# Slot tables made in pieces inside the light stages, and roots one turn sooner in the first layer

**Profiler page.** The page is one execution under the profiler, slowest core; times in us unless marked ns, Lnnn a source line. Parts: engine busy times, 40 slices in busy tenths (PEclk is TensorE's granted clock), DMA queues, the critical chain, the costliest instruction groups (busy, mean ns, idle before and its releaser), DMA issues. The chain is left out here.

```text
span 2316.6 us, 27610 instructions
## 1 busy us (share of the span) xinstructions
PE 1524.3 (66%) x7560; PEld 1072.9 (46%) x7560; DVE 1207.9 (52%) x2798; ACT 909.1 (39%) x2322; POOL 1141.7 (49%) x1100
## 2 busy tenths in 40 slices
PE   3876010128888845777787779999979999533331
PEld 1442000114344414666666657777758777422221
DVE  5776611149999944444444423434445555554541
ACT  4995000006888852222222214444424444222221
POOL 1000135325887867777100017777127777167675
PEclk9998555557889886766766769999979999655555
DMA  6990211117888844322100016777746666599983
GB/s 177 329 425 23 35 17 18 18 42 230 268 267 266 266 138 129 41 41 39 22 14 14 15 41 176 185 187 189 183 115 220 211 206 206 205 317 320 324 317 123
DMA packets 191786, 368.37 MB, mean 159 GB/s; under 512 B 101855, under 2 KB 116070, under 8 KB 188072
## 3 DMA queue, kind: packets, MB, share of 16 engines
q1 hardware_dynamic: 134708, 333.40, 44.1%
q0 software_dynamic: 36768, 23.08, 6.9%
q10 hardware_dynamic: 20179, 10.35, 1.6%
HBM read 191.61 MB, written 212.40 MB: 174 GB/s over the span
## 5 line engine op out<-in xcount | busy, mean ns | idle before, releaser
L1758 POOL DMA_INDIRECT slot_s<-slot_rows,slot_from_i x392 | 395.8, 1010 | 467.2 <-POOLq L1745 348.4
L1907 PE MATMUL p_sums<-p_hot,slot_s 128*66 128x256 f32 x784 | 293.0, 462 | 123.2 <-DVE p_hot L1801 120.1
L1259 POOL DMA_INDIRECT slot_g<-node_floats,slot_node_i x198 | 251.6, 1271 | 124.3 <-issue 63.1
L2132 POOL DMA_INDIRECT out<-slot_g,slot_node_i x198 | 198.2, 1001 | 131.7 <-SPq L2049 67.0
L1856 ACT ACTIVATE p_turn<-p_sums 66x512 f32<-66x512 f32 x196 | 116.1, 593 | 366.3 <-PE p_sums L1908 365.5
L1908 PE MATMUL p_sums<-ident,slot_g 128*66 128x128 f32 x1176 | 258.4, 306 | 0.0
L1754 POOL DMA_INDIRECT slot_s<-node_floats,slot_src_i x196 | 191.4, 977 | 68.9 <-issue 59.4
L1908 PEld LDWEIGHTS p_sums<-ident,slot_g 128*66 128x66 f32 x1176 | 182.0, 160 | 88.5 <-issue 46.5
L1918 PEld LDWEIGHTS p_prod<-slot_slot_w,p_turn 66*128 66x128 f32 x1188 | 194.0, 224 | 48.2 <-issue 45.9
L2086 PE MATMUL fr_ps<-ident,slot_s 128*128 128x128 f32 x392 | 96.2, 428 | 180.5 <-ACT slot_s L2074 180.5
L1813 DVE TENSOR_TENSOR slot_g<-p_r,slot_share 128x128 f32<-128x128 f32 x297 | 86.7, 292 | 230.4 <-ACT p_r L1864 230.2
(11 more groups left out here) (436 smaller groups left out, 3127.0 us busy)
## 6 DMA issues: line engine op xcount, KB each, us to landing
p_z<-z_units SPq DMA_DIRECT2D x98, 512.0 KB, 5.4
z_units<-p_z SPq DMA_DIRECT2D x98, 512.0 KB, 3.3
node_floats<-zero SPq DMA_DIRECT2D x21, 1232.0 KB, 32.2
node_floats<-slot_s SPq DMA_DIRECT2D x49, 528.0 KB, 5.0
slot_s<-node_floats SPq DMA_DIRECT2D x49, 528.0 KB, 6.7
slot_s<-x_rows SPq DMA_DIRECT2D x49, 512.0 KB, 4.1
z_units<-ds_z SPq DMA_DIRECT2D x49, 512.0 KB
slot_s<-z_units SPq DMA_DIRECT2D x49, 512.0 KB, 5.3
```

The costliest lines, as they stand in the source:

```text
L1259: pool.indirect_dma_start(out=slots.g[:, n, :], out_offset=None, in_=net.rows[:, :], in_offset=bass.IndirectOffsetOnAxis(ap=slots.node_i[: ...
L1758: pool.indirect_dma_start(out=slots.s[:, t, 0:GW], out_offset=None, in_=table[:, :], in_offset=bass.IndirectOffsetOnAxis(ap=slots.from_i[: ...
L1907: nc.tensor.matmul(view[:, j, :, :], slots.s[:, 2 * p + j, :], hot[p % HOTS][:, j, :, :], start=True, stop=False)
L2132: pool.indirect_dma_start(out=out[:, :], out_offset=bass.IndirectOffsetOnAxis(ap=slots.node_i[:, n:n + 1], axis=0), in_=slots.g[:, n, 0:F] ...
```

**Old kernel.**

- time, median of 3 runs (lowest to highest): 2318.06 us (2304.87 to 2322.78)
- the profiled execution's own time, and its span: 2318.74 us, 2316.6 us
- busy share of the span: PE, PEld, DVE, ACT, POOL: 66%, 46%, 52%, 39%, 49%
- the core's mean granted TensorE clock: 0.765

**Task.**

```python
h = jnp.maximum(_layernorm(x), 0.0)                  # x: 100000 x 64
# two hypergraph convolutions; 25000 edges (src, dst), 3125 hyperedges
e = B_inv * segment_sum((h @ W)[src], dst)           # nodes to hyperedges
y = D_inv * segment_sum(e[dst], src) + b             # hyperedges to nodes (relu between the two)
x = x + y
h = jnp.maximum(_layernorm(x), 0.0)
# three graph convolutions, each followed by relu and batch norm over the nodes
deg = zeros(N).at[dst].add(1.0) + 1.0;  dinv = rsqrt(deg)
agg = segment_sum((h @ W)[src] * dinv[src] * dinv[dst], dst) + dinv**2 * (h @ W) + b
h = batch_norm(relu(agg))
out = x + h
```

**Modification.** The body of `slot_tables` becomes the methods of a class, and its block goes. The constants and the clearing are issued by GpSimd in the block that counts nodes. The edges' loads, the fix keys and the first part of VectorE's work (`edges`) go to the end of the first hyperedges-to-nodes stage, the second part (`lengths`) to the end of the second nodes-to-hyperedges stage, the third (`places`, with the root and the sums) to the end of the second hyperedges-to-nodes stage. Four turned tables share two PSUM tensors in place of four. In the first hyperedges-to-nodes stage ScalarE and not VectorE copies the gathered scalars. In layer 0 a job's root is taken in the turn after its centring (before: two turns after), and its apply in the same turn, behind that turn's one-hot and copies; the variance comes ahead of the centring. The bodies of `edges`, `lengths` and `places` are the lines of before with `self.` in front.

```diff
+                tables.constants(pool)
...
                 if stage == 0:
                     with sort_rounds(dve) as i:
                         number_edges(dve, i)
+                else:
+                    tables.lengths(dve)
...
+                if stage == 1:
+                    tables.turn_edges(pe)
...
-        n_steps = (9, 9)[stage]
+        n_steps = (8, 9)[stage]
...
+                if stage == 0:
+                    tables.load(sp)
+                    tables.fix_keys(sp)
...
+                        if stage == 0 and u == 0:
+                            wait_alone(pool, scal_kept, i, net)
...
-                    if stage == 0:
-                        wait_alone(dve, scal_in, 16 * LANES * i + 16 * LANES, net)
-                        step(nc.vector.tensor_copy(net.scal[:, bass.ds(i * LANES, LANES), :], scal[:, :, :]))
                     assert step.n == n_steps
+                if stage == 0:
+                    tables.edges(dve)
+                else:
+                    tables.places(dve)
...
-                        act.wait_ge(scal_in, 16 * LANES * i)
                         nc.scalar.activation(src_i[:, :], tiles_of(net.src_idx, i), ACT.Copy).then_inc(idx_ready, 1)
+                        wait_alone(act, scal_in, 16 * LANES * i + 16 * LANES, net)
+                        nc.scalar.activation(net.scal[:, bass.ds(i * LANES, LANES), :], scal[:, :, :], ACT.Copy).then_inc(scal_kept, 1)
+                        wait_alone(act, scal_kept, i + 1, net)
                     else:
                         act.sem_inc(idx_ready, 1)
+                if stage == 1:
+                    tables.roots(act)
...
+                if stage == 1:
+                    tables.turn_places(pe)
...
-        self.s = sb("s", [P, TILES, AW])
...
+class SlotTables:
...
+    def turned(self, k):
+        at = k % 2 * 256
+        return self.ps[k // 2][:, at:at + TILES]
+
+    def turn(self, k, table):
+        nc, m, H = self.nc, self.m, HALF_T
+        for h in range(2):
+            nc.tensor.transpose(self.turned(k)[:, h * H:(h + 1) * H], table[:, h, :], self.net.ident[0:H, 0:H]).then_inc(m.turned.sem, 1)
...
+    def constants(self, pool):
+        nc, m, net, slots, H = self.nc, self.m, self.net, self.slots, HALF_T
+        nc.gpsimd.iota(slots.iota[:, :], pattern=[[1, P]], base=0, channel_multiplier=0,
+                       allow_small_or_imprecise_dtypes=True)
...
+        nc.gpsimd.memset(slots.g[:, :, :], 0.0)
...
+        nc.gpsimd.memset(slots.gram_mask[:, :, :], 0.0).then_inc(m.slots_step.sem, 1)
...
+    def load(self, sp):
...
+        sp.wait_ge(m.slots_step.sem, m.slots_step.at(1))
+        dst, src = tiles(net.sorted_dst), tiles(net.sorted_src)
+        sp.dma_start(self.dst_rows[:, :, :], net.sorted_dst.rearrange("(h q p) o -> q h (p o)", h=2, p=P)).then_inc(m.edges_in.sem, 16)
...
+    def fix_keys(self, sp):
...
+        sp.wait_ge(m.rows_ready.sem, m.rows_ready.at(1))
+        sp.dma_start(net.fix_keys[0:TILES].rearrange("(h q) -> q h", h=2), self.fix_key[:, :], allow_slow_non_contiguous=True).then_inc(m.keys_out.sem, 16)
...
+    def edges(self, dve):
...
+        dve.wait_ge(m.slots_step.sem, m.slots_step.at(1))
+        dve.wait_ge(m.edges_in.sem, m.edges_in.at(112))
+        step(nc.vector.tensor_copy(self.d[:, :, :], self.dst_rows[:, :, :]))
...
+    def lengths(self, dve):
...
+    def places(self, dve):
...
+        dve.wait_ge(m.keys_in.sem, m.keys_in.at(32))
+        for h in range(2):
+            for k in range(2):
+                nc.vector.tensor_scalar(slots.fix[:, 2 * h + k, :], self.keys_row[:, :], self.part_key[:, h, k:k + 1], None, ALU.is_equal
+                                        ).then_inc(m.rows_ready.sem, 1)
...
+    def roots(self, act):
+        nc, m, net, slots, H = self.nc, self.m, self.net, self.slots, HALF_T
+        act.wait_ge(m.root_in.sem, m.root_in.at(1))
+        nc.scalar.activation(self.root[:, :], self.degree[:, :], ACT.Sqrt).then_inc(m.root_out.sem, 1)
+
+    def turn_edges(self, pe):
+        nc, m, net, slots, H = self.nc, self.m, self.net, self.slots, HALF_T
+        pe.wait_ge(m.rows_ready.sem, m.rows_ready.at(2))
+        self.turn(0, self.s)
+        self.turn(1, self.key)
+
...
-    def vector(self, dve, step, p):
+    def vector(self, dve, step, p, late):
...
-        for n in self.starting(p):
-            centre(n)
-        for n in self.starting(p - 2):
-            apply(n)
-        for n in self.starting(p - 1):
-            variance(n)
+        if late:
+            for n in self.starting(p - 1):
+                apply(n)
+        else:
+            for n in self.starting(p - 1):
+                variance(n)
+            for n in self.starting(p):
+                centre(n)
 
     def scalar(self, act, p):
         nc, m, net = self.nc, self.m, self.net
-        for n in self.starting(p - 2):
+        for n in self.starting(p - 1):
             size = self.jobs[n][3]
             spread = self.spread[n % 4][:, 0:size]
             act.wait_ge(m.root_in.sem, m.root_in.at(n + 1))
...
                     if norm:
-                        norm.vector(dve, step, p + lag)
+                        norm.vector(dve, step, p + lag, False)
                     if 0 <= p < PAIRS:
                         hots(p)
                     if 2 <= p < PAIRS + 2:
                         parts(p - 2)
                     if 3 <= p:
                         rows(p - 3)
+                    if norm:
+                        norm.vector(dve, step, p + lag, True)
                     if dense and p % 2 and p >= 5 and p // 2 - 2 < NC:
                         count(p // 2 - 2)
...
-        with nc.sbuf_tensor("zero", [P, NP * XW // P // ZERO_PIECES], F32) as net.zero:
-            load_tables(net)
-            count_nodes(net)
-            nodes_to_hyperedges(net, 0, conv_sems)
-        hyperedges_to_nodes(net, 0, conv_sems)
-        nodes_to_hyperedges(net, 1, conv_sems)
-        hyperedges_to_nodes(net, 1, conv_sems)
         marks = Marks(nc, ctx)
         slots = Slots(nc, ctx, net)
-        slot_tables(net, marks, slots)
+        with ExitStack() as tables_ctx:
+            tables = SlotTables(nc, tables_ctx, net, marks, slots)
+            with nc.sbuf_tensor("zero", [P, NP * XW // P // ZERO_PIECES], F32) as net.zero:
+                load_tables(net)
+                count_nodes(net, tables)
+            tables.take_psum(tables_ctx)
+            nodes_to_hyperedges(net, 0, conv_sems, tables)
+            hyperedges_to_nodes(net, 0, conv_sems, tables)
+            nodes_to_hyperedges(net, 1, conv_sems, tables)
+            hyperedges_to_nodes(net, 1, conv_sems, tables)
+            tables.past()
+        slots.s = ctx.enter_context(nc.sbuf_tensor("slot_s", [P, TILES, AW], F32))
         dense_start(net, marks, slots)
         for layer in range(3):
             pass_messages(net, marks, slots, layer)
```

More of the change, by code:

```diff
@@ L319, in zero_conv, with count_nodes @@
         engine.dma_start(floats[:, bass.ds(i * width, width)], net.zero[:, 0:width]).then_inc(net.prepared, 16)
-def count_nodes(net):
+def count_nodes(net, tables):
     nc = net.nc
@@ L552, in _, with nodes_to_hyperedges @@
                 nc.tensor.matmul(before_ps[:, 0:NC], after[:, :], chunk_rows[:, :], start=False, stop=True).then_inc(rows_before, 1)
-def nodes_to_hyperedges(net, stage, sems):
+def nodes_to_hyperedges(net, stage, sems, tables):
     nc = net.nc
@@ L763, in _, with hyperedges_to_nodes @@
                     last.then_inc(sums_ready, 1)
-def hyperedges_to_nodes(net, stage, sems):
+                if stage == 1:
+                    tables.turn_edges(pe)
+def hyperedges_to_nodes(net, stage, sems, tables):
     nc = net.nc
@@ L788, in hyperedges_to_nodes @@
             ("n_last_in", "n_idx_ready", "n_to_ready", "n_gathered", "n_row_in", "n_row_used"))
[L789 to L790 removed]
+        mean_ready, turned_ready, mean_t_ready, product_ready, summed_ready, added, scal_in, scal_kept = (sems[n][0] for n in
+            ("n_mean_ready", "n_turned_ready", "n_mean_t_ready", "n_product_ready", "n_summed_ready", "n_added", "n_scal_in", "n_scal_kept"))
         dve_step = sems["n_dve_step"][stage]
         before_loop = 4
[L793 removed]
+        n_steps = (8, 9)[stage]
         def light_rounds(engine):
@@ L990, in __init__ @@
         self.moments = sb("moments", [P, 2, 2 * NC])
-        self.s = sb("s", [P, TILES, AW])
         self.g = sb("g", [P, CT, AW])
[L995 to L1000, removed]
+class SlotTables:
+    def __init__(self, nc, ctx, net, marks, slots):
+        self.nc, self.net, self.m, self.slots = nc, net, marks, slots
+        H = HALF_T
         def sb(name, shape, dt=F32):
             return ctx.enter_context(nc.sbuf_tensor(f"st_{name}", shape, dt))
[L1004 to L1007, removed]
+        self.src_rows, self.dst_rows = sb("src_rows", [H, 2, P], I32), sb("dst_rows", [H, 2, P], I32)
+        self.near_i = sb("near_i", [H, 2, 2], I32)
```

(185 more changed lines are left out.)

171 lines of the change are left out of this document (5 added, 166 removed).

**Estimate beforehand.** The prediction saw time lost in the slot tables' block, which runs alone, and in layer 0, where TensorE waits for one-hots. 2318 - 42 - 75 = 2201 us, so 2200 us, with 2150 to 2250 holding it 8 times in 10.

**Outcome.** Run time went down by 8.4%.

The kernel after takes 2120.44 us (median of 4 runs, 2119.84 to 2129.13), against 2318.78 us for the kernel before beside it: a ratio of 0.916, 95% interval 0.912 to 0.921. That is 198 us less, where 117 us were forecast, and outside the range of 2150 to 2250 us. The direction and the two places were as forecast; the sizes of both terms were not.

A forecast was written before the change was run, and what follows sets the result against it.

The forecast's parts named there:

- the two places: The slot tables' block between last light stage and dense pass, and layer 0, where TensorE waits for one-hots.
- both terms: 42 us taken off for the slot tables' block and 75 us for TensorE's waits in layer 0.
- The wait for one-hots: Layer 0: one-hots come before VectorE's wait for a root, so an estimated 75 us of TensorE's waiting goes.
- its cap: Layer 0: 1.43 us a pair gives 140 us over 98 pairs, limited to the page's 120.1 us for all layers.
- The 5 us of waiting for each root: Layer 0: VectorE stops about 5 us per root, 113.7 us for 26, before applying a normalisation and issuing the next one-hot.
- the cause that was named: Layer 0: two centring passes, 0.64 + 0.65 us, fall between the wait and the next one-hot every second pair.
- The clock: TensorE's clock could help further if its gaps close; named after the sum, with no size given.
- The tables: Block before the dense pass costs about 44 us; its pieces hide behind light stages, clearing under counting; 42 us taken off.
- The strongest way to be slower: Layer 0: the wait only moves to the next turn and centring adds 1.3 us in 49 turns, 64 us: 2340 us.

**Why the prediction was right in kind and too small.**

**The main cause.** The kernel became 198 us faster, and 160 us of it are layer 0 (503.4 to 343.4 us). Two things add up there. TensorE's busy time fell by 104 us for the same instructions, because its mean granted clock rose from 0.69 to 0.90 of 2.4 GHz when its gaps shrank; this is the largest part of the gain. Its idle time fell by 56 us. With the new order in layer 0 alone the kernel took 2152.8 us, with layer 0 at 346 us and a clock of 0.89; with the tables in pieces alone it took 2292.6 us, and layer 0 stayed at 510 us and 0.68.

**The wait for one-hots: right, a little too large.** The prediction held that VectorE's wait for a root stands ahead of every second one-hot, and that of TensorE's wait for one-hots, capped at 120 us, 75 us would go. It went from 120.1 to 63.8 us, so 56 us. Both the 63.0 us from which the prediction worked out a wait per pair and its cap hold one wait of 16.6 us ahead of the very first pair, which the change hardly touches (15.1 us after). Without it the 63.0 us are 46.4 us for 44 pairs, so 103 us for 98; that much stood to be gained, and 55 of it went. (The 5 us of waiting for each root are right for the whole layer, 249.8 us for 49; the line that was given for it, 113.7 for 26, makes 4.4.) What is left has the cause that was named: apply and two centring passes still stand between a root and the one-hot after it. One turn of the kernel after shows them, from the root's arrival to TensorE's start:

```profile
954.63 0.20 DVE L1716 RECIPROCAL norm_spread<-norm_spread 128x8 f32<-128x8 f32 x1 [1.50 <-ACT norm_spread L1742]
...
955.08 0.69 DVE L1718 SCALAR_TENSOR_TENSOR slot_s<-slot_s,norm_spread 128x512 f32<-128x512 f32 x1
...
956.18 0.67 DVE L1703 TENSOR_REDUCE norm_total<-slot_g 128x8 f32<-128x512 f32 x1
...
956.88 0.69 DVE L1704 SCALAR_TENSOR_TENSOR slot_g<-norm_total,slot_g 128x512 f32<-128x512 f32 x1
957.49 0.42 DVE L1848 TENSOR_TENSOR p_hot<-slot_iota,slot_key 128x256 f32<-128x256 f32 x1
...
957.97 0.65 PE L1956 MATMUL p_sums<-p_hot,slot_s 128*66 128x256 f32 x2 [1.33 <-DVE p_hot L1848]
```

**The clock: the step that failed.** "TensorE's clock could help further if its gaps close" was written behind the sum, with no term in it; the low end of the range, 2150, left 51 us under the sum for this and everything else. It is the largest term, 104 us. The profile before had shown it: the same 256-column matmul took 543 ns on average in layer 0 and 381 ns in layer 1, where TensorE hardly waits, with the clock at 0.69 and 0.97. Layer 1 of the kernel before, 1386 to 1731 us, by groups and by stretches:

```profile
L1907 PE MATMUL p_sums<-p_hot,slot_s 128*66 128x256 f32 x390 | 116.6, 381 | 0.0
```

```profile
1386.00:1731.00 345.00, 331.99 (x1989) 250.33 (x1987) 139.80 (x419) 153.12 (x395) 197.73 (x197) 0.97 0.66 174
```

That gaps in TensorE's work are the cause, and not the place in the program, is shown by the kernel before with four extra matmuls in the gap of every second pair: layer 0's clock was 0.96 and the kernel took 2197.4 us, 114 us less than before (2313.5 us beside it), with 51.6 us of added work and the order unchanged. The Trainium skill's page "TensorE: Matmul & The Clock Gate" (HAM oscillation — how this bites in real kernels) says, of a kernel whose matmuls wait for DMA between bursts, that such waits throttle the clock again, each time anew. The trace agrees in kind, though the waits here are for one-hots: the clock is 0.69 where a gap of about 2.2 us comes with every second pair (103.5 us in 47 waits, the first left out). How the clock follows from the length and the spacing of the gaps stays open: with the extra matmuls it was higher than in the kernel after (0.96 against 0.90), though the waits that were left were no shorter (1.4 and 1.3 us on average).

The clock and the waits are not independent. In a loop in which the root waits for the relu before it, and that for a product, slow matmuls lengthen the wait as well: with the gaps filled and the old order, VectorE's wait for roots fell from 250 to 134 us. The split into 56 and 104 us is one of idle and busy time, not of two separate causes.

**The tables: right that they hide, 13 us too much taken off.** 42 us were taken off for the block of the tables, and the dense pass starts 29 us sooner (510.05 to 480.98). The block itself gave what was forecast: with it 98.1 us passed from the start of the last light stage to the dense pass, and 53.0 us without, 45 us less. All three pieces do fit behind the light stages; the last ends 21 us before its block does. Two prices were left out. The first is the clearing of 128x13068 elements by GpSimd, which was put under counting as if it were free; a VectorE instruction that takes 0.26 us took 12.07 us beside it, and all of counting began 12 us later. With the table cleared by DMA instead, counting's first one-hot started at 33.4 us instead of 44.4, and the first light stage at 264.2 instead of 276.0. The Trainium skill's page "SBUF — State Buffer" (Who interferes with whom) names a mechanism for this: `tensor_scalar` can use the port pair that VectorE shares with GpSimd, and of two instructions that want the pair, the one that comes second is blocked until the first has ended. The trace agrees in that the tensor_scalar ended 0.7 us after the clearing, while the tensor_tensor just before it took its usual 0.36 us beside smaller GpSimd instructions; but the tensor_scalar's record starts 0.4 us before the clearing's, so that which of the two came second, the trace doesn't show. The second price is the second light stage, 58.7 instead of 53.9 us. GpSimd's first three row-adds there came 5.6 and 6.6 us apart, later ones about 4.0, in the stretch in which the tables' fix keys are written to memory and read back. Each row-add waits for the landing of the one before, and the slowest landing took 5.8 us there where 3.2 are usual; whether the keys' transfers are the cause was not tried.

**The strongest way to be slower** that the prediction named (the wait only moves on to the next turn, and centring is added to each second turn, 2340 us) did not come: VectorE's wait for roots shrank to 77 us, and TensorE's did not grow.

**What stays open.** The last stage gave 8 us in the profiled execution (314.3 to 306.2 us). Its code is the same in all kernels of this study, and it took 306, 309, 311 and 314 us in them. Where those 8 us come from was not tried. Nor was it found why the two parts together gave 193 us against the median of the experiments' own runs of the kernel before (2313.5 us), when alone they gave 161 and 21.

**What to carry to other kernels.**

Where TensorE waits in short gaps that come again in every turn, read the granted clock of that stretch beside the wait, and compare one instruction's mean duration with its mean where TensorE is full; if it is longer, closing the gaps can pay twice, and the second part can be the larger (here 104 us beside 56). A few extra matmuls into unused PSUM in the gap are a cheap test of this before the order is rebuilt. Work put "under" another stage on an idle engine isn't always free: here a GpSimd clear of 11 us held VectorE up by 12, so look first at whether VectorE works at that time, or clear by a DMA queue, which gave the 12 us of that stage back.

**What the runs showed of the hardware that was not expected.**

Adding work to the waiting engine made the kernel faster: 51.6 us of matmuls whose results nobody reads stood in a kernel that took 114 us less, with a mean granted clock in that stretch of 0.96 instead of 0.69. And one 196-element VectorE instruction took 12.07 us, 46 times its usual 0.26, while GpSimd cleared a table for 10.98 us. The kernel before already had small cases of it in the same place: the cast of the same size took 0.89 us beside a GpSimd iota of 0.79 us, and 0.26 us a moment later.
